# An LSTM stage with an FP4 feed-forward layer behind it: all feed-forward products moved behind the last step, and a row bias as two float32r products

## What was changed

All FFN products (gate-and-up, turning, down) with their quantization now stand behind the last step. The steps keep the row work that prepares the tiles: projection, norms, row quantization, and the turning of rows for tiles 0 to 4, which now have a place of their own for each tile. The gate-and-up result has two sets of three PSUM banks instead of one. The weights are quantized in 14 pieces instead of seven, down to step 11, and turned in steps 4 to 15. The projection's bias row, before one float32 product with a row of ones, becomes two float32r products, of its high and its low part; ScalarE and GpSimd make the parts once. Behind the last step each engine has a new order. Only places in memory are left out below.

```diff
@@ -29,7 +29,7 @@
 IC = (INNER + P - 1) // P
 GB = -(-2 * INNER // 512)
 GU = 2 * INNER // P
-WP = 7
+WP = T - 2
 BLK = 16
 WN = -(-(GU * D + DC * INNER) // (WP * BLK)) * BLK
 EPS = 1e-5
...
@@ -242,7 +245,8 @@
         l_h = [sem("l0_h"), sem("l1_h")]
         lp_ready = sem("lp_ready")
         ones_made = sem("ones_made")
-        power_made = sem("power_made")
+        bias_high = sem("bias_high")
+        bias_low = sem("bias_low")
         variance_ready = sem("variance_ready")
         root_ready = sem("root_ready")
         last_scales = sem("last_scales")
...
@@ -285,7 +289,9 @@
 
             return of_piece(w_ff, p, WN).rearrange("p (b k) -> p b k", k=BLK)
 
-        QUANT = (7, 8, 10, 12, 14, 16)
+        def xq_place(j):
+
+            return xq_parts[:, (0, 1, 4, 5, 6, 7, 2, 3)[j]]
 
         def loads(c, q):
 
@@ -426,6 +432,10 @@
             inverse_root(GT, GT)
             differences(1)
 
+            pool.wait_ge(bias_high, 1)
+            pool.tensor_tensor(bias_parts[:, 1], rows[0:1, 3, :], bias_parts[:, 0].bitcast(F32), ALU.subtract
+                               ).then_inc(bias_low, 1)
+
             for i in range(4):
                 pool.wait_ge(experts_high, i + 1)
                 if i == 0:
@@ -532,10 +541,10 @@
             weights_unit(2)
             inverse_root(GT + 2, 2)
             for t in range(T):
-                if t in QUANT:
-                    low_xq(QUANT.index(t))
                 if t >= 4 and t % 2 == 0:
                     inverse_root(t // 2 - 2, 1)
+                if t >= 6 and t % 2 == 0:
+                    low_xq(t // 2 - 3)
                 if t + 2 < WP:
                     if t + 3 < WP:
                         weights_unit(t + 3)
@@ -545,38 +554,40 @@
                     offset(2 * t + 1)
                 if t >= 4 and t % 2 == 0:
                     inverse_root(t // 2 - 2, 1)
-                if t == 6:
-                    weights_low()
-                if t - 1 in QUANT:
-                    inner_scaled(QUANT.index(t - 1))
+                if t in (11, 13):
+                    weights_low((t - 11) // 2)
                 if t >= 5 and t % 2:
                     rows_scaled((t - 5) // 2)
-                if t in (9, 11, 13, 15):
-                    residual((t - 9) // 2)
                 if t >= 3 and t % 2:
                     skip((t - 3) // 2)
-                if t in QUANT:
-                    inner_unit(QUANT.index(t))
-            inverse_root(6, 1)
             inverse_root(6, 1)
             low_xq(5)
+            inverse_root(6, 1)
+            inner_unit(0)
+            skip(7)
+            inner_scaled(0)
             rows_scaled(6)
-            skip(7)
+            inner_unit(1)
+            inverse_root(7, 1)
+            inner_scaled(1)
+            inverse_root(7, 1)
+            residual(0)
+            inner_unit(2)
+            residual(1)
             low_xq(6)
-            inverse_root(7, 1)
-            inner_unit(5)
-            inverse_root(7, 1)
-            residual(4)
+            inner_scaled(2)
             rows_scaled(7)
+            inner_unit(3)
+            residual(2)
+            inner_unit(4)
+            inner_scaled(3)
+            residual(3)
             low_xq(7)
-            inner_scaled(5)
-            inner_unit(6)
-            residual(5)
-            inner_unit(7)
-            inner_scaled(6)
-            inner_scaled(7)
-            residual(6)
-            residual(7)
+            for j in range(4, TILES):
+                if j + 1 < TILES:
+                    inner_unit(j + 1)
+                inner_scaled(j)
+                residual(j)
 
         @block.scalar
         def _(act_e):
@@ -622,6 +633,10 @@
             e.activation(ewu[:, 0, :], ewu[:, 0, :], ACT.Exp, scale=-1.0).then_inc(decay_exp, 1)
             evacuate_xtp(0)
             evacuate_xtp(1)
+            e.wait_ge(ones_made, 1)
+            e.activation(ones_r[:], ones[:], ACT.Identity)
+            e.wait_ge(vectors_in, 16)
+            e.activation(bias_parts[:, 0], rows[0:1, 3, :], ACT.Identity).then_inc(bias_high, 1)
             for g in range(G):
 
                 e.wait_ge(kvr_ready, 3 * g + 1)
...
                 e.wait_ge(xqt_turned, j + 1)
-                src = ps[:, 5, 0:D].rearrange("p (c r) -> p c r", c=DC)
+                if j >= 2:
+                    e.wait_ge(xq_low, j - 1)
+                src = ps[:, (7 if j == 5 else 6) if j >= 5 else 5, 0:D].rearrange("p (c r) -> p c r", c=DC)
                 e.activation(xq_raw[:, j % 2], src, ACT.Identity).then_inc(xqt_raw, 1)
-                e.activation(xq_parts[:, j % 2, 0], src, ACT.Identity).then_inc(xqt_ready, 1)
+                e.activation(xq_place(j)[:, 0], src, ACT.Identity).then_inc(xqt_ready, 1)
 
             def tanh_gate(j):
                 e.wait_ge(gu_ready, j + 1)
                 if j >= 1:
                     e.wait_ge(gu_used, j)
-                e.activation(ff_tanh, gu[:, 0:INNER], ACT.Tanh, scale=0.5).then_inc(tanh_ready, 1)
+                e.activation(ff_tanh, gu[j % 2][:, 0:INNER], ACT.Tanh, scale=0.5).then_inc(tanh_ready, 1)
...
@@ -761,63 +777,49 @@
             for t in range(T):
                 if t >= 2:
                     keep_state1(t - 2)
-                if t in QUANT:
-                    keep_xq(QUANT.index(t))
+                if t >= 6 and t % 2 == 0:
+                    keep_xq(t // 2 - 3)
                 lstm_act(0, t + 1)
                 if t >= 5 and t % 2:
                     last_norm((t - 5) // 2)
-                if t in (9, 11, 13, 15):
-                    keep_hqt((t - 9) // 2)
-                if t == 6:
-                    keep_gu(2)
-                    high_gu()
                 lstm_tanh(0, t + 1)
-                if t < 6:
-                    if t:
-                        lstm_act(1, t)
-                    keep_state0(t)
-                    if t:
-                        lstm_tanh(1, t)
-                else:
+                if t:
                     lstm_act(1, t)
+                keep_state0(t)
+                if t:
                     lstm_tanh(1, t)
-                if t == 5:
-                    keep_gu(0)
-                    keep_gu(1)
-                if t in (6, 7, 8):
-                    keep_dn(t - 6)
-                if t in (9, 11, 13, 15):
-                    keep_down((t - 9) // 2)
+                if t in (4, 6, 8):
+                    keep_gu(t // 2 - 2)
+                if t in (10, 12):
+                    high_gu((t - 10) // 2)
+                if t in (12, 14, 15):
+                    keep_dn((12, 14, 15).index(t))
                 if t >= 3 and t % 2:
                     gelu((t - 3) // 2)
-                if t >= 6:
-                    keep_state0(t)
-                if t >= 3 and t % 2:
                     exp_back()
-                if t in QUANT:
-                    tanh_gate(QUANT.index(t))
 
             keep_state1(T - 2)
+            lstm_act(1, T)
             keep_xq(5)
-            lstm_act(1, T)
-            keep_hqt(4)
+            lstm_tanh(1, T)
+            keep_state1(T - 1)
+            tanh_gate(0)
+            gelu(7)
             last_norm(6)
-            lstm_tanh(1, T)
-            tanh_gate(5)
-            keep_state1(T - 1)
-            gelu(7)
-            keep_down(4)
-            keep_xq(6)
-            tanh_gate(6)
+            tanh_gate(1)
+            keep_hqt(0)
+            tanh_gate(2)
+            keep_down(0)
             last_norm(7)
-            keep_xq(7)
-            keep_hqt(5)
-            keep_down(5)
-            tanh_gate(7)
-            keep_hqt(6)
-            keep_down(6)
-            keep_hqt(7)
-            keep_down(7)
+            for j in range(1, TILES):
+                keep_hqt(j)
+                if j + 2 < TILES:
+                    tanh_gate(j + 2)
+                keep_down(j)
+                if j == 1:
+                    keep_xq(6)
+                if j == 3:
+                    keep_xq(7)
 
         @block.vector
         def _(e):
...
@@ -1218,33 +1220,34 @@
                     lstm_cell(1, t)
                 if t >= 4 and t % 2 == 0:
                     final_rows(t // 2 - 2)
-                if t - 1 in QUANT:
-                    inner_round(QUANT.index(t - 1))
                 if t >= 5 and t % 2:
                     rows_unit((t - 5) // 2)
                     rows_round((t - 5) // 2)
-                if t in QUANT:
-                    inner_scales(QUANT.index(t))
             skip_stats(6)
             gained(6)
+            lstm_pre(1, T)
+            lstm_cell(1, T)
             final_rows(6)
-            lstm_pre(1, T)
+            inner_scales(0)
             last_scale(6)
-            lstm_cell(1, T)
             rows_unit(6)
+            inner_round(0)
             rows_round(6)
-            inner_scales(5)
+            inner_scales(1)
             skip_stats(7)
             gained(7)
+            inner_round(1)
             final_rows(7)
+            inner_scales(2)
```

(157 more changed lines are left out.)

## What the kernel has to compute

```python
def step(carry, x_t):                          # two layers, 16 steps
    for l, (w_ih, w_hh, bias) in enumerate(layer_params):
        h, c = carry[l]
        gates = x @ w_ih.T + h @ w_hh.T + bias
        i_g, f_g, g_g, o_g = jnp.split(gates, 4, axis=-1)
        c = jnp.exp(f_g) * c + jnp.exp(i_g) * jnp.tanh(g_g)
        h = jax.nn.sigmoid(o_g) * jnp.tanh(c)
        x = h
...
proj_out = jax.nn.gelu(lstm_out @ proj_w.T + proj_b, approximate=False)
x = proj_out + input_seq                       # then a layer norm
...
def fp4_linear(x, w):                          # blocks of 16, grid 0 .5 1 1.5 2 3 4 6
    return jnp.einsum('bsk,nk->bsn', fp4_quant_dequant(x), fp4_quant_dequant(w))
gate, y = fp4_linear(x, w_gate), fp4_linear(x, w_up)      # 256 -> 704
return fp4_linear(jax.nn.silu(gate) * y, w_down)          # 704 -> 256
```

## Where the time went without the edit

| Figure | Before |
|---|---|
| Median of three runs | 567.42 us |
| The profiled execution's own time | 568.27 us |
| Its span | 566.5 us |
| TensorE products busy | 475.5 us (84%) |
| VectorE busy | 418.2 us (74%) |
| GpSimd busy | 227.9 us (40%) |
| ScalarE busy | 169.9 us (30%) |
| Gate-and-up products, all | 34.8 us |

### Its profile

How to read it: one execution, slowest core, us unless ns; L and a number is a source line. 1 busy time by engine, 2 the same in 40 slices (tenths; PEclk the granted TensorE clock), 3 DMA queues, 4 the chain that set the end, 5 groups by cost and what they waited for, 6 DMA issues and landing times.

```text
span 566.5 us, 5611 instructions
## 1 busy us (share of the span) xinstructions
PE 475.5 (84%) x1936; PEld 304.2 (54%) x1936; DVE 418.2 (74%) x737; ACT 169.9 (30%) x359; POOL 227.9 (40%) x205
## 2 busy tenths in 40 slices
PE   5989999998797989959677898899989989692726
PEld 4878888887442557857542233244444434352514
DVE  3489999798589959876665886588868687767170
ACT  0123433233022124520011243753525253431111
POOL 1545555373312424870536771353231323223231
PEclk9999999999898977967898998998999999897767
DMA  8999997511920000100000000000000000000000
GB/s 328 423 423 420 422 371 311 207 45 44 438 116 1 2 0 0 38 0 0 2 0 0 1 1 1 0 1 1 1 10 0 11 1 10 9 1 10 0 9 19
DMA packets 8139, 52.08 MB, mean 92 GB/s; under 512 B 936, under 2 KB 1968, under 8 KB 2992
## 3 DMA queue, kind: packets, MB, share of 16 engines
q1 hardware_dynamic: 8112, 51.74, 22.6%
HBM read 50.69 MB, written 1.05 MB: 91 GB/s over the span
## 4 chain that ended last, share of the span: by engine, by line
PE 43%; DVE 34%; ACT 8%; issue 5%; DMA 5%; POOL 4%; SPq 1%; DVEq 0%; POOLq 0%; ACTq 0%
PE ps L1295 15%; PE ps L1358 8%; PE ps L1259 6%; PE ps L1444 6%; DMA arena<-in_x 5%; PE ps L1522 4%; DVE attw L1123 2%; DVE bst L836 2%; DVE cst L1132 2%; DVE xn L866 2%; DVE pooled L1130 2%; DVE pooled L1128 1%; DVE arena L949 1%; POOL rs L384 1%; DVE arena L992 1%
## 5 line engine op out<-in xcount | busy, mean ns | idle before, releaser
L1295 PE MATMUL ps<-arena 128*128 128x256 f32 x512 | 115.1, 387 | 8.3 <-DMA arena<-in_x 8.2
L1295 PEld LDWEIGHTS ps<-arena 128*128 128x128 f32 x512 | 99.1, 194 | 23.4 <-DMA arena<-in_x 9.5
L392 POOL TENSOR_TENSOR arena<-arena,pooled 128x2048 f32<-128x2048 f32 x16 | 58.9, 3684 | 64.6 <-DVE pooled L923 64.6
L1444 PE MATMUL ps<-arena,h0T 128*64 128x512 f32 x248 | 63.5, 637 | 1.7 <-ACT h0T L690 1.4
L614 ACT ACTIVATE arena<-arena 128x2048 f32<-128x2048 f32 x16 | 30.6, 1911 | 89.1 <-POOL arena L392 89.1
L918 DVE TENSOR_REDUCE pooled<-arena 128x128 f32<-128x2048 f32 x16 | 36.4, 2278 | 19.2 <-DMA arena<-in_xg 19.2
L1358 PE MATMUL ps<-high,x_high_low 128*128 128x512 f32 x128 | 44.3, 468 | 4.8 <-DVE h L1053 4.8
L494 POOL TENSOR_TENSOR arena<-arena 128x704 f32<-128x704 f32 x16 | 22.7, 1421 | 58.1 <-DVE arena L1177 36.1
L921 DVE TENSOR_REDUCE pooled<-arena 128x128 f32<-128x2048 f32 x16 | 36.4, 2277 | 4.2 <-PE ps L1259 4.2
L930 DVE TENSOR_REDUCE pooled<-arena 128x128 f32<-128x2048 f32 x16 | 36.4, 2278 | 1.4 <-ACT arena L614 1.4
L1522 PE MATMUL ps<-gu_parts,xq_parts 128*128 128x512 f32 (+1 forms) x144 | 34.8, 398 | 1.5 <-ACT xq_parts L739 1.5
(11 more groups left out here) (175 smaller groups left out, 817.9 us busy)
## 6 DMA issues: line engine op xcount, KB each, us to landing
arena<-in_xg SPq DMA_DIRECT2D x16, 1024.0 KB, 15.6
arena<-in_x SPq DMA_DIRECT2D x15, 1024.0 KB, 13.7
arena<-in_lstm_w SPq DMA_DIRECT2D x1, 4096.0 KB, 22.7
arena<-in_convw SPq DMA_DIRECT2D x3, 1024.0 KB, 16.9
arena<-in_experts SPq DMA_DIRECT2D x1, 2048.0 KB, 7.7
arena<-in_w_gu SPq DMA_DIRECT2D x1, 1408.0 KB, 10.7
params<-in_params SPq DMA_DIRECT2D x1, 1038.0 KB, 25.3
arena<-in_convw SPq DMA_DIRECT2D x2, 512.0 KB, 6.1
```

The source lines that it names most:

```text
L392: pool.tensor_tensor(xg[n % XG], xg[n % XG], bc(mean[:, c % 2, cc * CR + r0:cc * CR + r0 + P].unsqueeze(2), [P, P, BS]), ALU.subtract).the ...
L1295: ins = e.matmul(ps[:, 2 * (c % 2) + o, 0:CR], convw[:, k, cc, o * P:(o + 1) * P], xin[:, k // 4, k % 4, cc], start=(k == 0 and cc == 0), ...
L1444: ins = e.matmul(ps[u * SEQ:(u + 1) * SEQ, bank], src[:, cc], lstm_w[:, w, cc, u], start=(start and cc == 0), stop=(stop and cc == DC - 1))
```

## Expected

A GpSimd residual-before-scaling loop was to bound the tail behind the stage: 451 + 19 + 5 x 12 + 2 x 10 + 9 = 559 us, plus 2 for a slow product, minus 1 for the bias: 560 us, range 547 to 574.

## Measured

New time over old: 1.0088, so slower.

The kernel after takes 571.54 us (median of 13 runs, 568.37 to 573.9), the kernel before 566.45 us (13 runs, 564.74 to 568.11). The ratio is 1.0088, with an interval of [1.0064, 1.0113]: slower by 0.9%. The profiled execution took 571.57 us, its span is 569.7 us.

The account below looks back on a forecast made before the run.

Parts of the forecast that it names:

- The end of the LSTM stage: Recurrent stage: without FFN products in the steps it ends near 451 us, not 499.2, 48 us earlier.
- ten steps at 3.4 us: Steps 5 to 15: about ten steps run at the pace of early steps without FFN products, each saving 3.4 us.
- A pair of steps: Recurrent stage: two steps without FFN products take 19.9 us, against 26.6 us with one tile's products.
- The bias row: Projection: two float32r products in place of one float32 product gain perhaps 1 us.
- The loop on GpSimd: Behind the last step: a tile's residual precedes the next scaling, about 12 us for tiles 1 to 5, 10 for the last two.
- The half-speed products in the loop: Behind the last step: gaps drop TensorE's clock now and then, a down product taking 5.29 instead of 3.05 us; 2 us added.
- one slow product: Tail: 2 us added for a single half-speed product, such as a down product at 5.29 instead of 3.05 us.
- until the first tile was quantized: From the stage's end to the first quantized inner tile: some 19 us.
- the strongest way to the other side: Tail rival: an often idle TensorE stretches each of seven tiles by 2 to 3 us, 574 us; slower overall 0.28.

## Afterwards

### Why the prediction was wrong

The forecast was 560 us, 547 to 574, faster with a chance of 0.66. The measured time, 571.54 us, lay in the range but on the other side of the kernel before (566.45 us). The main cause of the outcome is the tail behind the last LSTM step: with eight tiles in place of three it grew by 51.5 us (67.3 to 118.8 us in the two profiles), and the steps without FFN products gave only 48.3 us. The tail is long because its tiles run one behind the other. From tile 2 on GpSimd's program has the residual of a tile ahead of the next tile's scaling, so the next turning waits for the down product of this tile; and in the waits TensorE's clock falls to the lower level, which stretches the products that the loop consists of. With the residuals, and the low parts of two tiles' rows, moved behind the next scaling, and nothing else changed, the kernel took 561.47 us instead of 571.54; with useless products in TensorE's waits, and the order as it was, 563.54 us.

Point by point:

- **The end of the LSTM stage**, forecast at 451 us for 499.2: 450.9 in the profile, but by luck. The terms given for it, ten steps at 3.4 us and 10 us from the end, make 44 us and not the 48 that were taken off (47 with eleven steps). A pair of steps was to take 19.9 us; it took 21.8 on average from step 6 to step 14, where TensorE waits up to 3.4 us in every second step for a row that GpSimd scales. From the start of step 2 to that of step 15 the stage gained 166.5 - 133.8 = 32.7 us (310.01 to 476.50 us before, 302.74 to 436.56 after), and its end 8.3. Not foreseen, and what made up for it, was that step 2 begins 7.3 us earlier. For a part of it the trace has a reason ahead of the stage: three GpSimd operations on a weight piece of 304 columns take 0.84 + 0.85 + 0.70 us and not 1.50 + 1.49 + 1.22 as with 608, they stand in front of an inverse root that VectorE waits for, and TensorE's wait behind it is 2.29 us for 4.75, 2.5 of the 7.3 us. That is read from the traces; no run changed the pieces alone.
- **The bias row** as two float32r products, forecast at 1 us: its two products take 0.50 us for one float32 product's 0.69, over eight projections 8 x 0.19 = 1.5 us at most. It decides nothing here; it was not run alone.
- **The loop on GpSimd**, named in the forecast as residual ahead of the next scaling: right in kind. Another reading, that ScalarE's order (a tile's tanh behind the copies of another tile's turned rows) holds the tail, fell: with that order swapped alone the kernel took 570.44 us, and turnings stayed 15.0, 14.5 and 13.4 us apart.
- **The half-speed products in the loop** are the step that failed. The forecast gave "about 12 us" for each of tiles 1 to 5, 10 us for the last two and 9 us to the end, 89 us with products at full speed, and added 2 us "for one slow product". From the first turning to the end the profile has 102.5 us; with the useless products in TensorE's waits, which keep most of the loop at full speed, it has 91.9. So the loop itself was sized about right, and the clock cost 10.6 us between these two profiles, 8 us between the medians, where 2 were added. Tile by tile, measured between turnings, it is 12.2, 12.1, 15.0, 14.5, 13.5 us, then 12.8 and 10.9, and 11.6 to the end. That is 7.2 + 3.7 + 2.6 = 13.5 us over the terms, and 16.3 us until the first tile was quantized, instead of 19, gives 2.7 back: 559 + 13.5 - 2.7 - 0.1 = 569.7, the span. Not one product ran slow but two of every tile except tile 1: the turning and the gate-and-up product that follows it at tiles 0 and 2 to 4, the turning and the down product at tiles 5 to 7. From tile 1 to tile 2, with all products at full speed, the loop took 12.1 us, the forecast's term. Over tiles 2 to 7 the stretch is 6 x 0.69 us on turnings, 1.9 + 1.8 + 1.4 on gate-and-up and 2.6 + 2.7 + 2.7 on down (full speed 0.85, 4.08 and 3.05): 17 us at most. The forecast named this as the strongest way to the other side, half-speed products that stretch each of seven tiles by 2 to 3 us, 574 us; that is what happened, with a price of 2 us in the sum itself.

The granted clock in the tail of the kernel after is 0.72 on average from 467 to 570 us, and 0.50, the lower of the two levels (1.2 of 2.4 GHz), from 550 to 560 us, where TensorE had waited 4.6 us ahead of 547.14. With the useless products it is 0.94 from 470 to 562 us. The Trainium skill's page "TensorE: Matmul & The Clock Gate", section "HAM oscillation — how this bites in real kernels", describes such a loop, short bursts of products with waits for DMA between them, in which each burst starts at the low clock, and advises to regroup the loop so that more products stand together ahead of a wait. This case's trace agrees on the bursts, with waits for another engine in the place of DMA: behind waits of 2.6 to 4.6 us each turning from tile 2 on took 1.54 us instead of 0.85. With GpSimd's order changed as above, and on ScalarE the tanh of a later tile moved ahead of the copies of this one's turned rows, the kernel took 554.11 us. But half-speed products remained there as well (a down product of 5.14 us for 3.05), so the order of work was not the whole remedy. There a VectorE operation also took 1.59 us instead of 0.53 for five tiles, beside a scaling of GpSimd that had stood elsewhere; what each of the two cost was not measured.

What stays open is how the 10 us of the loop and the 8 us of the clock add up: no run had both the new order and the added products. Nor was the size of the loop's other terms tested one by one.

### What to carry to other kernels

Work taken off a stage that is full has to be costed where it lands: here a tile cost 11 to 15 us behind the last step, and had cost 26.6 - 21.8 = 4.8 us more for a pair of steps inside it, where other work filled its waits. When a tail is laid out tile by tile over several in-order engines, write out for each engine what stands in front of the next tile's work; a cheap last operation, here a residual of 0.72 us, should not stand ahead of the next tile's input. And if the loop that comes out makes TensorE wait in every turn (2.6 to 4.6 us ahead of each turning here), put the half-speed price of the products behind the wait into the sum, not into a rival.

### What the runs showed of the hardware that was not expected

- A high busy share of TensorE hid a low clock: in the kernel after it was busy for 7.9 us of the 10 between 490 and 500 us, at a granted clock of 0.66; a gate-and-up product there took 6.01 us instead of 4.08, and that time counts as busy. The busy share alone did not tell a slow loop from a full one.
- Added work made the kernel faster: 20 products of no use (three of them take 2.84 us at full speed) stood in the gaps, and the time fell from 571.54 to 563.54 us.
- A VectorE operation on 128x704 float32 numbers took 1.59 us beside a GpSimd operation of the same size, which took 1.59 us as well instead of 1.39, and 0.53 us where no such operation ran beside it. A new order on one engine can so change the price of work on another.
